# A fused attention and feed-forward layer: sums of squares taken through PSUM, centring in pieces, and statistics taken earlier for the first four token tiles

## The diff under test

The eight PSUM banks become one tensor, so that an instruction can span two banks. From tile 6 on ScalarE squares a tile in four parts of 1024 columns, one into SBUF and three into two pairs of banks (`squares_wide`), and VectorE adds them in four steps, of which each reads one operand from PSUM (`add_first` to `add_fold`); V then has two banks in turn, and tile 15 a third. The sum over partitions takes four products where it was one. GpSimd centres a tile in four pieces and does tiles 0 to 11 ahead of the first weights, and these are requested after half of V of tile 15. For tiles 0 to 3 a product with one column gives the sum of the features (`mean`), so that variance, rows and V of these tiles come ahead of `tokens`. The low parts of the diagonals are made by ScalarE out of small remainders that VectorE computes, and the router's scale and bias are applied to all tiles at once in a later step.

```diff
-        bank = [es.enter_context(nc.psum_tensor(f"pb{i}", [128, 512], F32)) for i in range(8)]
+        pb = es.enter_context(nc.psum_tensor("pb", [128, 4096], F32))
+        bank = [pb[:, 512 * i:512 * i + 512] for i in range(8)]
...
+        parw = f32(50944, 1024)
+        acw = [f32(55040, 512), f32(59136, 512)]
+        psq = [pb[:, 1024:2048], pb[:, 3072:4096]]
+        def tbank(t):
+            return bank[2] if t == NT - 1 else bank[t % 2]
+        def vbank(t):
+            return bank[4 + t] if t < 4 else bank[6] if t == NT - 1 else bank[4 + t % 2]
...
             def centre(t):
                 e.wait_ge(s_rwc, t + 1)
-                x3 = xn4[:, t]
-                e.tensor_tensor(x3, x3, rowb[t % 2][:, 0:128].unsqueeze(1).to_broadcast([128, 32, 128]), ALU.add).then_inc(s_cp, 1)
+                e.wait_ge(s_lg, t + 1)
+                for j in range(4):
+                    x3 = xn4[:, t, 8 * j:8 * j + 8, :]
+                    e.tensor_tensor(x3, x3, mean_row(t).unsqueeze(1).to_broadcast([128, 8, 128]),
+                                    ALU.add).then_inc(s_cp, 1)
...
-            for t in range(NT - 9, 10):
+            for t in range(NT - 9, NPC):
                 centre(t)
-            e.wait_ge(s_v, NT)
+            e.wait_ge(s_vh, 1)
             e.dma_start(out=wslot[0][:, 0:2048], in_=wblk[0][:, 0:2048]).then_inc(s_w[0], 16)
             e.dma_start(out=wslot[1][:, 0:2048], in_=wblk[0][:, 2048:4096]).then_inc(s_w[1], 16)
             e.dma_start(out=wslot[2][:, 0:2048], in_=wblk[1][:, 0:2048]).then_inc(s_w[2], 16)
+            e.wait_ge(s_v, NT)
...
-            for t in range(10, NPC):
-                centre(t)
...
+            def add_first(t):
+                e.wait_ge(s_sqx, 48 + 4 * (t - 6) + 2)
+                e.drain()
+                e.tensor_tensor(parw, parw, psq[0], ALU.add).then_inc(s_op1, 1)
+            def add_second(t):
+                e.wait_ge(s_sqx, 48 + 4 * (t - 6) + 3)
+                e.drain()
+                e.tensor_tensor(parw, parw, psq[1], ALU.add).then_inc(s_op2, 1)
+            def add_third(t):
+                e.wait_ge(s_sqx, 48 + 4 * (t - 6) + 4)
+                e.drain()
+                e.tensor_tensor(psq[0][:, 0:512], parw[:, 0:512], psq[0][:, 0:512], ALU.add)
+                e.tensor_tensor(parw[:, 512:1024], parw[:, 512:1024], psq[0][:, 512:1024], ALU.add)
+            def add_fold(t):
+                e.drain()
+                if t >= 8:
+                    e.wait_ge(s_ss, t - 1)
+                e.tensor_tensor(acw[t % 2], parw[:, 512:1024], psq[0][:, 0:512], ALU.add).then_inc(s_acc, 1)
+            def variance(t):
+                e.wait_ge(s_ss, t + 1)
+                if t < 4:
+                    e.wait_ge(s_mean, t + 1)
+                else:
+                    e.wait_ge(s_lg, t + 1)
+                pm, pq = stat(t)
+                e.tensor_scalar(nm[:, t:t + 1], pm, -1.0 / DM, None, ALU.mult)
+                e.drain()
+                e.tensor_scalar(m2[:, t:t + 1], nm[:, t:t + 1], nm[:, t:t + 1], None, ALU.mult)
+                e.drain()
+                e.scalar_tensor_tensor(out=nv[:, t:t + 1], in0=pq, scalar=-1.0 / DM, in1=m2[:, t:t + 1],
+                                       op0=ALU.mult, op1=ALU.add)
+                e.drain()
+                e.tensor_scalar(nv[:, t:t + 1], nv[:, t:t + 1], 0.0, None, ALU.min).then_inc(s_var, 1)
+            def value_mean(t):
+                pv = vbank(t)
+                e.wait_ge(s_v, t + 1)
+                e.scalar_tensor_tensor(out=pv, in0=csv, scalar=nm[:, t:t + 1], in1=pv, op0=ALU.mult, op1=ALU.add)
...
+            def inverse(t):
                 e.wait_ge(s_sd, t + 1)
                 e.reciprocal(rt[:, t:t + 1], sd[:, t:t + 1]).then_inc(s_rt, 1)
...
+                e.tensor_copy(hb[:, 0:1], nm[:, t:t + 1])
+                e.drain()
+                e.tensor_copy(hb[:, 1:2], rt[:, t:t + 1])
+                e.tensor_scalar(nml[:, t:t + 1], hb[:, 0:1], nm[:, t:t + 1], -1.0, ALU.subtract, ALU.mult)
+                e.drain()
+                e.tensor_scalar(rtl[:, t:t + 1], hb[:, 1:2], rt[:, t:t + 1], -1.0, ALU.subtract, ALU.mult).then_inc(s_lo, 1)
+            def value_out(t):
+                e.drain()
+                e.scalar_tensor_tensor(out=vt4[:, t, :, 0:128], in0=vbank(t).rearrange("p (k c) -> p k c", c=128),
                                        scalar=rt[:, t:t + 1], in1=bvrow.rearrange("p (k c) -> p k c", c=128),
                                        op0=ALU.mult, op1=ALU.add).then_inc(s_vadd, 1)
...
             for t in range(4):
                 reduce_x(t)
+                variance(t)
+                inverse(t)
             e.wait_ge(s_csv, 4)
...
+            e.tensor_copy(csv, bank[2]).then_inc(s_cvc, 1)
+            e.drain()
+            e.wait_ge(s_bv, 16)
+            for t in range(4):
+                value_mean(t)
+                value_out(t)
             e.wait_ge(s_csa, 1)
             e.tensor_copy(csa, bank[3][:, 0:138]).then_inc(s_csc, 1)
...
+            e.drain()
+            token_mean(0)
+            token_mean(1)
             reduce_x(4)
+            token_mean(2)
+            token_mean(3)
+            reduce_x(5)
             for t in range(4, NT - 3):
...
+                variance(t)
+                value_mean(t)
+                token_mean(t)
+                add_first(t + 2)
+                add_second(t + 2)
+                inverse(t)
+                add_third(t + 2)
+                value_out(t)
+                add_fold(t + 2)
+            add_first(NT - 1)
+            add_second(NT - 1)
+            add_third(NT - 1)
+            add_fold(NT - 1)
             for t in range(NT - 3, NT):
...
+                variance(t)
+                value_mean(t)
+                token_mean(t)
+                inverse(t)
+                value_out(t)
...
+            def squares_wide(t, j0):
+                e.wait_ge(s_x[t], 16)
+                for j in range(j0, j0 + 2):
+                    if j == 0:
+                        e.wait_ge(s_acc, t)
+                    elif j == 1:
+                        e.wait_ge(s_csc, 1)
+                    elif j == 2 and t == 6:
+                        e.wait_ge(s_vadd, 4)
+                    elif j == 2:
+                        e.wait_ge(s_op2, t - 6)
+                    else:
+                        e.wait_ge(s_op1, t - 5)
+                    e.activation((parw, psq[0], psq[1], psq[0])[j], xnt[:, 4096 * t + 1024 * j:4096 * t + 1024 * j + 1024], AF.Square,
+                                 bias=0.0, scale=1.0).then_inc(s_sqx, 1)
...
+                if i == 1:
+                    e.wait_ge(s_rt, t + 1)
+                if i == 2:
+                    e.wait_ge(s_lo, t + 1)
+                col = (nm, rt, nml, rtl)[i]
+                a = e.activation(dg[:, 128 * i:128 * i + 128], c_id[:], AF.Copy, bias=0.0, scale=col[:, t:t + 1])
+                if i == 3:
+                    a.then_inc(s_dh, 1)
...
-                if t >= 2:
+                if t >= 6:
                     e.wait_ge(s_rw, 16 * (t - 1))
-                    e.wait_ge(s_cp, min(t - 1, NPC))
...
             for t in range(4, NT - 3):
-                root_diagonals(t)
-                squares(t + 2)
-                if t == NT - 4:
-                    squares(NT - 1)
+                squares_wide(t + 2, 0)
+                root_var(t)
+                diagonal(t, 0)
+                squares_wide(t + 2, 2)
+                for i in range(1, 4):
+                    diagonal(t, i)
                 row_copy(t)
+            squares_wide(NT - 1, 0)
+            squares_wide(NT - 1, 2)
...
-                if t >= 4:
+                if t in (4, 5):
                     e.wait_ge(s_vadd, t - 3)
+                elif t == NT - 1:
+                    e.wait_ge(s_acc, NT)
+                elif t >= 6:
+                    e.wait_ge(s_vadd, t - 1)
                 for fc in range(32):
-                    mm = e.matmul(bank[4 + t % 4][:, 128 * k:128 * (k + n)], xn4[:, t, fc, :],
+                    mm = e.matmul(vbank(t)[:, 128 * k:128 * (k + n)], xn4[:, t, fc, :],
                                   wv4[:, k:k + n, fc, :], start=fc == 0, stop=fc == 31)
                 if k + n == 4:
                     mm.then_inc(s_v, 1)
+                elif t == NT - 1:
+                    mm.then_inc(s_vh, 1)
             def column_sums(k):
...
+            def mean(t):
+                e.wait_ge(s_x[t], 16)
+                if t == 0:
+                    e.wait_ge(s_ini, 1)
+                if t == 3:
+                    e.wait_ge(s_var, 3)
+                for fc in range(32):
+                    mm = e.matmul(stat(t)[0], xn4[:, t, fc, :], c_m32[:, 0:1], start=fc == 0, stop=fc == 31)
+                mm.then_inc(s_mean, 1)
             def square_sum(t):
                 e.wait_ge(s_acc, t + 1)
-                if t >= 2:
+                if 4 <= t < NT - 1:
                     e.wait_ge(s_lev, t - 1)
```

(148 more changed lines are left out.)

88 lines of the change are left out of this document (23 added, 65 removed).

## The computation

```python
xn = (x - mean(x)) / sqrt(var(x) + 1e-5)              # x [4, 2048, 4096]
q, k = rope((xn @ wq + bq).heads(32)), rope((xn @ wk + bk).heads(8))
v = xn @ wv + bv
s = softmax(q @ k.T / sqrt(128)) @ v                  # 4 query heads share a k, v head
w = sparsemax(xn @ W_router.T + b_router)             # 8 experts
h = xn @ lora_A                                       # 8 x 16 columns
g = silu(xn @ W_base.T + b_base + (h * w) @ lora_B)
out = x + s * g
```

## The kernel as it stood

| | before |
|---|---|
| time, median of 3 (lowest to highest) | 1813.96 us (1812.33 to 1817.55) |
| the profiled execution: its time, its span | 1816.28 us, 1814.4 us |
| clock granted to TensorE, mean of a core | 0.962 to 0.968 |
| busy: PE, VectorE, ScalarE, GpSimd | 91%, 47%, 53%, 11% |
| value(14) and value(15) end, first weights are requested | 282.2 us, 282.81 us |
| 400 to 420 us: PE busy, granted clock | 20.00 of 20.00 us, 1.00 |
| 182 to 205 us: PE, VectorE, ScalarE, GpSimd busy | 17.44, 21.40, 5.74, 13.68 us |
| 205 to 228 us: PE, VectorE, GpSimd busy, granted clock | 12.15, 20.92, 9.88 us, 0.81 |
| one `value` and one `tokens` (32 products each) at full clock | 7.07 us, 2.14 us |
| DMA share, 0 to 113 us | 0.93 to 1.02 |

### One profiled run, no edit

How to read it: one execution, slowest core, us unless ns; L and a number is a source line. 1 busy time by engine, 2 the same in 40 slices (tenths; PEclk the granted TensorE clock), 3 DMA queues, 4 the chain that set the end, 5 groups by cost and what they waited for, 6 DMA issues and landing times.

```text
span 1814.4 us, 35937 instructions; the slowest of 8 cores (1806.9 to 1814.4 us)
## 1 busy us (share of the span) xinstructions
PE 1659.2 (91%) x11424; PEld 922.1 (51%) x11424; DVE 848.2 (47%) x2021; ACT 960.0 (53%) x1513; POOL 203.7 (11%) x241
## 2 busy tenths in 40 slices
PE   2836676689999999999999999999999999999998
PEld 2714343235555555555555555555555555555555
DVE  2598985862435343424254434252543343425252
ACT  2223252136555666665556666655556666666667
POOL 1264514000000000000000000000000000000000
PEclk9968888989999999999999999999999999999999
DMA  9972005034233334343434343333333334333321
GB/s 142 171 137 48 1 1 88 21 71 85 74 75 76 83 86 89 84 86 79 71 77 82 79 91 92 79 87 73 76 78 82 82 86 89 86 88 77 82 63 50
DMA packets 88885, 143.80 MB, mean 79 GB/s; under 512 B 41584, under 2 KB 41600, under 8 KB 86016
## 3 DMA queue, kind: packets, MB, share of 16 engines
q0 software_dynamic: 13968, 61.50, 21.6%
q1 hardware_dynamic: 74736, 80.01, 15.6%
HBM read 177.79 MB, written 16.79 MB: 107 GB/s over the span
## 4 chain that ended last, share of the span: by engine, by line
PE 80%; DVE 9%; DVEq 3%; DMA 3%; issue 2%; ACT 2%; POOL 1%; ACTq 0%; SPq 0%; POOLq 0%
PE pb L867 52%; PE pb L884 13%; PE pb L900 12%; DVE ar L398 5%; DMA ar<-wvp 2%; PE pb L756 2%; DVEq L413 1%; ACT ar L649 1%; DVEq L522 1%; PE pb L870 1%; DMA xnt<-xt 1%; DVE ar L400 1%; POOL xnt L271 0%; DVEq L428 0%; DVE pb L421 0%
## 5 line engine op out<-in xcount | busy, mean ns | idle before, releaser
L867 PE MATMUL pb<-xnt,ar 128*128 128x512 bf16 x4608 | 1174.1, 381 | 0.0
L715 ACT ACTIVATE ar<-pb,cneg 128x512 bf16<-128x512 f32 x1024 | 696.9, 686 | 535.8 <-PE pb L900 528.3
L867 PEld LDWEIGHTS pb<-xnt,ar 128*128 128x128 bf16 x4608 | 452.3, 98 | 443.8 <-issue 11.0
L884 PEld LDWEIGHTS pb<-vt,ar 128*128 128x128 bf16 x4096 | 302.1, 98 | 204.3 <-issue 1.7
L900 PE MATMUL pb<-ar 128*128 128x512 bf16 x1024 | 388.0, 379 | 1.2 <-ACT ar L715 1.2
L884 PE MATMUL pb<-vt,ar 128*128 128x129 bf16 x4096 | 378.6, 220 | 0.6 <-ACT ar L715 0.4
L598 DVE TENSOR_TENSOR ar<-pb,ar 128x512 f32<-128x512 f32 x144 | 99.0, 688 | 159.8 <-PE pb L867 87.5
L398 DVE TENSOR_TENSOR ar<-ar 128x512 f32<-128x512 f32 x112 | 130.4, 1164 | 54.3 <-ACT ar L649 41.3
L604 DVE SCALAR_TENSOR_TENSOR ar<-ar 128x512 bf16<-128x512 f32 x64 | 44.3, 692 | 187.3 <-ACT ar L736 171.2
L499 DVE RECIPROCAL rz<-pb 128x2 f32<-128x2 f32 x128 | 15.3, 160 | 240.8 <-PE pb L884 237.8
L305 POOL TENSOR_TENSOR root<-bnd,c_half 128x1 f32<-128x1 f32 x64 | 36.4, 568 | 769.4 <-DVE bnd L565 769.4
(11 more groups left out here) (104 smaller groups left out, 836.8 us busy)
## 6 DMA issues: line engine op xcount, KB each, us to landing
ar<-rrow SPq DMA_DIRECT2D x144, 256.0 KB, 3.6
ar<-wblk POOLq DMA_DIRECT2D x56, 512.0 KB, 6.5
xnt<-xt POOLq DMA_DIRECT2D x16, 1024.0 KB, 26.8
ar<-xr SPq DMA_DIRECT2D x64, 256.0 KB, 2.9
out<-ar SPq DMA_DIRECT2D x64, 256.0 KB, 2.7
ar<-wblk POOLq DMA_DIRECT2D x16, 544.0 KB, 6.1
ar<-wvp POOLq DMA_DIRECT2D x4, 1024.0 KB, 33.1
ar<-law POOLq DMA_DIRECT2D x1, 1104.0 KB, 25.2
```

The costliest lines, as they stand in the source:

```text
L715: e.activation(exps[n % 4], bank[n % 3][:], AF.Exp, bias=cneg[:, u % 8:u % 8 + 1], scale=RSC).then_inc(s_exp, 1)
L867: mm = e.matmul(ps[:].rearrange("p (t c) -> p t c", c=128), wj, xn4[:, 4 * b:4 * b + 4, j, :], start=j == 0, stop=kind != "G" and j == 31)
L884: mm = e.matmul(bank[3 + k // 2][:, 256 * (k % 2):256 * (k % 2) + 129], exps[m % 4][:, 128 * k:128 * k + 128], vt4[:, i, u // 16, 0:129], ...
```

## Measured

The kernel now needs 3.5% less time.

| | before | after |
|---|---|---|
| time, median of 4 (lowest) | 1814.97 us (1812.33) | 1751.81 us (1750.92) |
| ratio, 95% interval | | 0.965 (0.9631 to 0.967) |
| first fill (first product of the K and Q blocks) starts, mean of 8 cores | 299.9 us | 235.5 us |
| clock granted, mean of a core | 0.962 to 0.968 | 0.980 to 0.983 |

The kernel became 63.2 us faster, and its first fill starts 64.4 us earlier: what follows took as long as before, within 1.2 us. These are the page's lines that answer to those of before.

A forecast was written before the change was run, and what follows sets the result against it. VectorE, its adds held under GpSimd's centring, was taken to bound the first stage. 44 us over seven passes and 25 to 35 before tile 5 put the first fill near 240 against 303.14: 1814 - 62 = 1752 us, range 1736 to 1778.

The forecast's parts named there:

- adds which read PSUM are not held: First stage, tile 6 on: all adds read PSUM, so GpSimd stops holding them; 1024 columns take about 1.25 us.
- TensorE then bounds the pass over one tile: First stage: VectorE's pass falls to some 9 us, so TensorE takes over at 11.5 us a pass, 6 less.
- seven passes, tile 5 to tile 12, gain 44 us: First stage: each pass 6 us shorter than the 17.75 us of before, over seven passes 44 us.
- tile 5's pass starts 25 to 35 us earlier: Before tile 5: V, variance and rows of four tiles move under the loads; start near 125 us instead of 155.
- V ends near 230 us and the first fill starts near 240: End of the first stage: pass 12 near 206, V ends near 230, first fill near 240 us against 303.14.
- the gain is kept to the end: After the first fill: nothing that bounds changes to 397 us, then TensorE is full at clock 1.00; 62 us stay.
- The way to the other side: First stage: PSUM adds held too, two V banks chain V; 18.5 us a pass, end near 1820; slower 0.03.

## Looking back

### Why the prediction was right in its total, and where its terms missed

The main cause, shown: GpSimd's centring of the tiles held instructions of VectorE whose operands both lay in SBUF, the adds of the squares above all, and that set the pace of the first stage. With the centring cut short (a thirty-second of its columns) the kernel before reached its first fill, the first product of the K and Q blocks behind the stage, 90.8 us earlier (299.9 to 209.1 us, mean of the cores) with all its adds unchanged; the changed kernel with its centring cut to an eighth reached it 31.8 us earlier (235.5 to 203.7). So the change brought the cost of the centring from 91 to 32 us, 59 of the 64.4 us that it gained there. Everything else in it (five adds a tile for nine, statistics and V of four tiles ahead of the router's product, weights requested earlier) is worth 209.1 - 203.7 = 5.4 us once the centring is short.

Not all of the 91 us is the hold. A held instruction is one whose time in the profile grows by the GpSimd work beside it. On its slowest core the kernel before shows eleven of them, 82 us longer together than alone: eight adds, each 7.5 to 7.7 us longer, two instructions for the low parts of the diagonals (8.14 and 8.15 us instead of 0.34), and at the end of the stage the second of these two rows, 6.22 us instead of 0.22:

```profile
294.11 0.27 ACT L677 COPY ar<-pb 128x128 f32<-128x128 f32 x1 [15.60 <-POOL xnt L271]
...
295.76 6.22 DVE L432 SCALAR_TENSOR_TENSOR ar<-ar,c_br 128x8 f32<-128x8 f32 x1
```

The first row is no hold: ScalarE waited by semaphore until GpSimd had centred tile 10, which took 8 us from 285.99. The change took that wait out of ScalarE's program and put the centring ahead of the first weights.

The gain can be split in another way. With the adds still reading SBUF and one centring instruction a tile, the changed kernel reached the first fill at 273.4 us, 26.5 us ahead of the kernel before; operands in PSUM then brought 41.6 us (231.8), and the four pieces took 3.7 back (235.5). With both operands in SBUF the centring cost 273.4 - 203.6 = 69.8 us, where the kernel before paid 90.8: so 21 of those 26.5 us, too, are centring that the other engines no longer wait for. The runs do not show which part of the change did that.

What the operands do is shown as well: with the same wide adds reading SBUF instead of PSUM, and four pieces a tile as in the changed kernel, the first fill came 30.8 us later (266.3 us), and with the centring cut short it did not matter where they read (203.6 against 203.7 us). The Trainium skill, in "SBUF — State Buffer", section "Who interferes with whom", has a VectorE instruction with two SBUF inputs contend with a GpSimd instruction that reads SBUF, and one with at most one SBUF input, outside the 2-port modes, not. The traces agree: 8.24 us for an add of 0.69 out of SBUF, 1.22 us for an add out of PSUM inside 8.43 us of centring.

The steps of the forecast, one by one (a pass is the time from the mean taken off V of one tile to that of the next; times are of the slowest core unless said otherwise):

- That adds which read PSUM are not held: right, 1.22 us for 1024 columns during centring.
- That TensorE then bounds the pass over one tile, at 11.5 us: right in kind, too long by 1.6 us. The pass took 9.94 us, with TensorE busy 23.00 of 23.00 us. I had put some 1.3 us beside the two products for the sums and rows and another 1 us as margin; the sums, rows and waits together took 0.73 us (9.94 - 7.07 - 2.14).
- That seven passes, tile 5 to tile 12, gain 44 us: they gained 39.3 (109.5 us before, 70.2 after). I let all seven take 17.75 us before; the last two took 10.5 and 10.2, as the centring of tiles 10 and 11 had been put off until after the weights' request. That is also why 44 and some 30 us ahead of tile 5 make 74, where the forecast's marks (303 to 240 us) give only 63.
- That tile 5's pass starts 25 to 35 us earlier, near 125 us: this term was mis-sized. It started at 137.46 us, 17.8 earlier. I had the adds of tiles 4 and 5 held by single pieces; one add of tile 4 was held for 33.41 us, through fifteen of them in a row. This is the largest miss of the sum.
- That V ends near 230 us and the first fill starts near 240: 229.5 and 237.2 us on the slowest core. The late start and the shorter passes made up for each other. After V 7.7 us were enough where 20.9 had been needed, as no centring of 15.96 us lay in between: in the kernel before, the way from tile 12's pass to the first fill took 38.4 us (mean of the cores), and 25.1 with the centring cut short. In the changed kernel it took 29.5, with or without long centring. With the centring short in both kernels, the new order thus costs 4.4 us there and gains 8.2 ahead of tile 5 and 1.6 in the passes, the 5.4 us of above.
- That the gain is kept to the end: right, 64.4 us at the first fill and 63.2 us in the time.
- The way to the other side, that adds with an operand in PSUM are held as well, did not come. Its 18.5 us a pass was not even reached with both operands in SBUF (14.2 us with four pieces a tile, 14.9 with one instruction).

The median of 1751.81 us thus met the forecast of 1752 partly by terms that cancelled: tile 5's pass started 12.5 us later than forecast, the seven passes after it took 10.3 us less in all (70.2 for 80.5), the way from tile 12's pass to the end of V 2.2 us less (21.8 for 24), and that from V to the first fill 2.3 us less (7.7 for 10). That these cancelled was luck; the mechanism was right but for the pieces, which gave the adds of tile 4 no turn.

### What to carry to other kernels

Where a VectorE instruction in the timeline takes as long as the GpSimd instruction beside it, cut the GpSimd work short in a trial: that gives in one run, before any rewriting, a bound on what the hold costs (91 us here, of which 8 were a plain wait for GpSimd's result). Then make the instructions that overlap read at most one operand from SBUF; one that is left can be held for long, as the add of tile 4 here with its 33.41 us, about the 32 us that the centring still cost. To cut the GpSimd work into pieces is no substitute: it brought 7.1 us where all adds read SBUF, against 41.6 us for operands in PSUM, and it cost 3.7 us in the changed kernel, all of it ahead of tile 5, where the adds still read SBUF.

### What the runs showed of the hardware

Pieces of GpSimd work do not reliably give VectorE a turn. In the changed kernel, on cores 1, 2, 4, 6 and 7, the first add of tile 4 was held for 33.4 to 34.4 us, through fifteen or sixteen GpSimd instructions of 2.1 us each and the requests of three loads between them. On cores 0, 3 and 5 the adds took turns with the pieces of the first centring, and then three of them were held through the four pieces of a whole tile each. Core 0:

```profile
78.73 1.79 DVE L429 TENSOR_TENSOR ar<-ar 128x512 f32<-128x512 f32 x1 [0.16 <-issue]
80.68 2.40 DVE L429 TENSOR_TENSOR ar<-ar 128x512 f32<-128x512 f32 x1 [0.16 <-issue]
...
85.79 8.79 DVE L429 TENSOR_TENSOR ar<-ar 128x512 f32<-128x512 f32 x1 [0.16 <-issue]
94.74 8.78 DVE L429 TENSOR_TENSOR ar<-ar 128x512 f32<-128x512 f32 x1 [0.16 <-issue]
```

These three cores began the pass of tile 4 some 4 us earlier (122.2 to 122.8 us against 125.9 to 126.7). The Trainium skill, in "SBUF — State Buffer", section "SBUF: two separate sides", tells of a lock that is held for one whole instruction; the 33.41 us here span fifteen. What decides whether a waiting add gets in between two of them was not isolated and stays open. The four pieces of a tile also took 8.39 us together where one instruction took 7.99.
